# A transformer layer on eight cores: shared score buffers, value products in eights, key spill ahead of the query weights

### What does this kernel compute?

```
h = x + attention(layernorm(x))          # 16 heads of 64, causal, x is 4 x 4096 x 1024
qk = ln @ Wqk + bqk;  v = ln @ Wv + bv
out = softmax(mask(q @ k.T / 8)) @ v
y = h + ffn(layernorm(h))
ffn: a = silu(x @ w1.T * s1) * (x @ w2.T * s2)     # 1024 -> 4096, ternary weights
     a = gelu(a @ h1.T * sh1); a = gelu(a @ h2.T * sh2)   # 4096 -> 4096
     a @ w3.T * s3                                  # 4096 -> 1024
```

### What was edited?

The last two chunks of a pair (128 columns each) write their scores into the free columns of the buffers of the two chunks before them, so that a pair has 8g + 6 steps instead of 8g + 8; one exponential covers both, one mask multiplies both, and VectorE adds the two parts one after the other. There are ten exponential buffers instead of six. Value products go in bursts of eight chunks. The key spill of block 0 is issued ahead of the query weights. In block 0, statistics and transposes of the next block come later. The first group's steps are spread over the slots of blocks 2 to 7 without the three slots from the square root on.

```diff
-NP = 6
+NP = 10
+LUMP = 8
-    ytmp = [sb(f"ytmp{i}", [128, 512], F32) for i in range(2)]
+    ytmp = [sacc[:, i, :] for i in range(2)]
     E_of = lambda g: 8 * g + 8
+    W_of = lambda g: 8 * g + 6
+    rides = lambda g, c: c >= 8 * g + 4
+    close_at = lambda g: 6 if g > 0 else 4
+    tp0 = lambda a: 12 if a == 0 else v0(a) + 3
...
     def first_steps(a, r):
-        done = lambda s: int(68 * min(1.0, max(0.0, (s - 50) / (147 - 50))))
-        return done(before(a) + r + 1) - done(before(a) + r)
+        def place(a, r):
+            n = 0 if a < 2 else 13 * (a - 2) + 8 * ((a - 2) // 2)
+            return n + min(r, v0(a) - 2) + max(0, r - v0(a) - 1)
+        done = lambda a, r: int(52 * min(1.0, max(0.0, (place(a, r) - 8) / (place(NBLK - 1, 12) - 8)))) if a >= 2 else 0
+        return done(a, r + 1) - done(a, r)
...
     def pool(gp):
         for s_, dst, src in ((s_wk, wqk_bf[:, :, 1024:2048], wqk_d[:, 1024:2048]),
-                             (s_wv, wv_bf[:], wv_d),
-                             (s_wq, wqk_bf[:, :, 0:1024], wqk_d[:, 0:1024])):
+                             (s_wv, wv_bf[:], wv_d)):
...
             gp.dma_start(out=k_sp.rearrange("h p s -> p h s")[:, :, a * 512:(a + 1) * 512], in_=kst[:]
                          ).then_inc(s_ksp, 16)
+            if a == 0:
+                for h in range(2):
+                    gp.dma_start(out=wqk_bf[:, :, h * 512:(h + 1) * 512],
+                                 in_=wqk_d.rearrange("(i p) o -> p i o", p=128)[:, :, h * 512:(h + 1) * 512]
+                                 ).then_inc(s_wq[h], 16)
...
         def scores(g, hp, c):
-            for rt in (0, 64):
-                ins = tensor.matmul(sc_buf(m)[:, rt * 8 + aw:rt * 8 + 512],
-                                    keys(n)[rt:rt + 64, c * 128:(c + 1) * 128], qb[rt:rt + 64, hp, aw:512],
-                                    start=True, stop=True)
+            parts = [(c, aw, 512, 0)] + ([(c + 2, 128, 256, 256)] if rides(g, c) else [])
+            for ch, lo, hi, back in parts:
+                for rt in (0, 64):
+                    ins = tensor.matmul(sc_buf(m)[:, rt * 8 + lo:rt * 8 + hi],
+                                        keys(n)[rt:rt + 64, ch * 128:(ch + 1) * 128], qb[rt:rt + 64, hp, lo + back:hi + back],
+                                        start=True, stop=True)
...
-                    if c % 4 == 0:
-                        for j in range(4):
-                            if c > 0:
-                                av(g, hp, c - 4 + j)
-                            elif hp > 0:
-                                av(g, hp - 1, E - 4 + j)
+                    if c == 0 and hp > 0:
+                        for j in range(last, W):
+                            av(g, hp - 1, j)
+                    if c > 0 and c % LUMP == 0:
+                        for j in range(c - LUMP, c):
+                            av(g, hp, j)
...
         for a in range(NBLK):          # VectorE
-                st0 = 3 + 3 * (a % 2)
+                st0 = 9 if a == 0 else 3 + 3 * (a % 2)
...
-                if r == v0(a):
+                if r == (12 if a == 0 else v0(a)):
                     ln_nb(i, rs_n(i))
```

More of the change, by code:

```diff
@@ L155, in _build @@
     E_of = lambda g: 8 * g + 8
+    W_of = lambda g: 8 * g + 6
+    rides = lambda g, c: c >= 8 * g + 4
     pair_n = lambda g, hp: g * 8 + hp
-    chunk_n = lambda g, hp, c: 8 * sum(E_of(i) for i in range(g)) + hp * E_of(g) + c + 1
-    group_end = lambda g: chunk_n(g, 7, E_of(g) - 1)
-    pair_end = lambda n: chunk_n(n // 8, n % 8, E_of(n // 8) - 1)
+    chunk_n = lambda g, hp, c: 8 * sum(W_of(i) for i in range(g)) + hp * W_of(g) + c + 1
+    group_end = lambda g: chunk_n(g, 7, W_of(g) - 1)
+    pair_end = lambda n: chunk_n(n // 8, n % 8, W_of(n // 8) - 1)
+    close_at = lambda g: 6 if g > 0 else 4
     sac_n = lambda g, hp, c: chunk_n(g, hp, 0) - 1 - pair_n(g, hp) + max(c, 1)
@@ L183, in earlier @@
     def earlier(g, hp, c, k):
[L185 to L188, removed]
+        n, c = pair_n(g, hp), c - k
+        while c < 0:
+            n -= 1
+            if n < 0:
+                return None
+            c += W_of(n // 8)
+        return n // 8, n % 8, c
     def steps_at(g, slot):
-        n = 4 * E_of(g) + (3 if g + 1 < NGRP else 0)
+        n = 4 * W_of(g) + (3 if g + 1 < NGRP else 0)
         return (slot + 1) * n // 128 - slot * n // 128
     def first_steps(a, r):
-        done = lambda s: int(68 * min(1.0, max(0.0, (s - 50) / (147 - 50))))
-        return done(before(a) + r + 1) - done(before(a) + r)
+        def place(a, r):
[3 more added lines that the diff above has]
+        return done(a, r + 1) - done(a, r)
     own = lambda g: x_kv.rearrange("(t w p) d -> p t w d", w=2, p=128)[:, 4 * g:4 * g + 4, 0, :]
@@ L227, in first_group @@
             for hp in range(8):
-                for c in range(8):
+                for c in range(W_of(0)):
                     if c == 2 and hp >= 1 and hp + 1 < 8:
@@ L426, in av @@
             if c >= 8 * g:
[L427 to L432, removed]
+                tensor.wait_ge(s_msk, n * 6 + c - 8 * g + 1)
+            parts = [(c, aw, 512, 0)] + ([(c + 2, 128, 256, 256)] if rides(g, c) else [])
+            for ch, lo, hi, back in parts:
+                for pi in range(2):
+                    ins = tensor.matmul(pav[pi * 64:(pi + 1) * 64, lo + back:hi + back],
+                                        values(n)[:, ch * 128 + pi * 64:ch * 128 + (pi + 1) * 64],
+                                        ptb[:, (m - 1) % NP, pi * 512 + lo:pi * 512 + hi],
+                                        start=(ch == 0), stop=(ch == E_of(g) - 1), skip_group_check=True)
             ins.then_inc(s_av, 1)
@@ L453, in attention @@
         def attention(g, k):
-            E = E_of(g)
+            W = W_of(g)
+            last = (W - 1) // LUMP * LUMP
             if g == 0:
@@ L466, in attention @@
                     tensor.wait_ge(s_kld[n % 2], 16 * (n // 2 - 3))
-                for c in range(0, E, k):
-                    if c == 6 and hp > 0:
+                for c in range(0, W, k):
+                    if c == close_at(g) and hp > 0:
                         out_transposes(n - 1)
@@ L473, in attention @@
                         denominators(n - 1)
-                    if c % 4 == 0:
-                        for j in range(4):
-                            if c > 0:
-                                av(g, hp, c - 4 + j)
-                            elif hp > 0:
-                                av(g, hp - 1, E - 4 + j)
+                    if c == 0 and hp > 0:
[4 more added lines that the diff above has]
+                            av(g, hp, j)
                     yield
-            for j in range(4):
-                av(g, 7, E - 4 + j)
+            for j in range(last, W):
+                av(g, 7, j)
             yield
@@ L529, in pe @@
                     lengths(a, 1)
-                if v0(a) + 3 <= r < v0(a) + 7:
-                    t = r - v0(a) - 3
+                if tp0(a) <= r < tp0(a) + 4:
+                    t = r - tp0(a)
                     tensor.wait_ge(s_xf, tr_n(a + 1, t) - 1)
@@ L670, in chunk @@
             vector.wait_ge(s_exp, m)
-            if c >= 8 * g:
-                rel = c - 8 * g
+            if rides(g, c):
+                both = p_[:, :, 128:384].rearrange("p h (k q) -> p h k q", q=128)
+                own_mask = maskt[:, c % 2:c % 2 + 1, :].rearrange("p o (k q) -> p o k q", k=1)
+                vector.tensor_tensor(both, both, own_mask.to_broadcast([128, 2, 2, 128]), ALU.mult).then_inc(s_msk, 1)
+            elif c >= 8 * g:
                 vector.tensor_tensor(p_[:, :, aw:aw + 128], p_[:, :, aw:aw + 128],
-                                     maskt[:, rel % 2:rel % 2 + 1, :].to_broadcast([128, 2, 128]), ALU.mult
+                                     maskt[:, c % 2:c % 2 + 1, :].to_broadcast([128, 2, 128]), ALU.mult
                                      ).then_inc(s_msk, 1)
@@ L678, in chunk @@
                 vector.tensor_tensor(sacc[:], halves(ptb[:, (m - 2) % NP, :]), p_, ALU.add).then_inc(s_sac, 1)
+            elif rides(g, c):
+                vector.tensor_tensor(sacc[:, :, aw:512], sacc[:, :, aw:512], p_[:, :, aw:512], ALU.add)
+                vector.drain()
+                vector.tensor_tensor(sacc[:, :, 384:512], sacc[:, :, 384:512], p_[:, :, 128:256], ALU.add
+                                     ).then_inc(s_sac, 1)
             elif c > 1:
@@ L716, in attention @@
                         chunk(g, hp, c + j)
-                    if c + k == E:
+                    if c + k == W:
                         vector.drain()
@@ L736, in y_out @@
                 vector.wait_ge(s_mm3, mm3_n(b, half * 4 + 3, t))
-                vector.tensor_tensor(ytmp[t % 2][:], acc3[t], s3b[:, half * 512:(half + 1) * 512], ALU.mult
+                vector.tensor_tensor(ytmp[t % 2], acc3[t], s3b[:, half * 512:(half + 1) * 512], ALU.mult
                                      ).then_inc(s_yt, 1)
```

(10 more changed lines are left out.)

### Where does the old version spend its time?

How to read it: one execution, slowest core, us unless ns; L and a number is a source line. 1 busy time by engine, 2 the same in 40 slices (tenths; PEclk the granted TensorE clock), 3 DMA queues, 4 the chain that set the end, 5 groups by cost and what they waited for, 6 DMA issues and landing times.

```text
span 3165.9 us, 44747 instructions; the slowest of 8 cores (3159.7 to 3165.9 us)
## 1 busy us (share of the span) xinstructions
PE 3113.3 (98%) x16226; PEld 1354.0 (43%) x16226; DVE 1105.5 (35%) x1576; ACT 1568.3 (50%) x1709; POOL 158.8 (5%) x186
## 2 busy tenths in 40 slices
PE   6989999999999999999999999999999999999999
PEld 2434444444444444444444444444444444444444
DVE  3477611333333213444444214555555410000001
ACT  2454435666665236767776137777777422101010
POOL 2332300000000000000000000000000000000000
PEclk9999999999999999999999999999999999999999
DMA  9634274444445543444445643344443444444444
GB/s 193 182 100 122 81 227 140 145 160 147 147 156 177 199 148 134 159 140 140 141 141 175 207 164 128 138 158 160 134 147 119 136 162 156 148 158 147 159 146 146
DMA packets 82802, 480.23 MB, mean 152 GB/s; under 512 B 8864, under 2 KB 15264, under 8 KB 34464
## 3 DMA queue, kind: packets, MB, share of 16 engines
q1 hardware_dynamic: 60864, 396.63, 37.6%
q0 software_dynamic: 21728, 80.75, 8.6%
HBM read 454.27 MB, written 29.36 MB: 153 GB/s over the span
## 4 chain that ended last, share of the span: by engine, by line
PE 96%; DMA 2%; ACT 1%; DVE 1%; issue 1%; DVEq 0%; POOL 0%; SPq 0%; ACTq 0%; POOLq 0%
PE pf L580 57%; PE psc L559 14%; PE psc L411 5%; PE pav L429 4%; PE pf L602 3%; PE psc L602 3%; PE pf L506 2%; PE pf L521 2%; PE pk L506 1%; PE pf L514 1%; DMA k_sp<-kst 1%; PE pk L521 1%; DMA wring<-wall 0%; PE pz L442 0%; PE pk L514 0%
## 5 line engine op out<-in xcount | busy, mean ns | idle before, releaser
L580 PE MATMUL pf<-bbuf,wring 128*128 128x512 bf16 x4096 | 910.2, 379 | 0.0
L580 PE MATMUL pf<-abuf,wring 128*128 128x512 bf16 x4096 | 909.9, 379 | 0.0
L680 DVE TENSOR_TENSOR sacc<-sacc,ptb 128x1024 f32<-128x1024 f32 (+3 forms) x576 | 604.6, 1050 | 410.1 <-ACT ptb L867 370.2
L867 ACT ACTIVATE ptb<-psc,mbp 128x1024 bf16<-128x1024 f32 (+3 forms) x640 | 599.4, 983 | 193.5 <-PE psc L411 184.4
L580 PEld LDWEIGHTS pf<-abuf,wring 128*128 128x128 bf16 x4096 | 388.6, 98 | 495.5 <-issue 44.2
L580 PEld LDWEIGHTS pf<-bbuf,wring 128*128 128x128 bf16 x4096 | 388.9, 98 | 492.9 <-issue 42.2
L559 PE MATMUL psc<-xn_fm,wring 128*128 128x512 bf16 x2048 | 442.9, 379 | 1.8 <-DVE vst L791 1.1
L867 ACT ACT_TABLE_LOAD x194 | 248.9, 1283 | 164.4 <-PE psc L411 160.5
L929 ACT ACT_TABLE_LOAD x190 | 243.8, 1283 | 154.8 <-PE pf L580 152.3
L559 PEld LDWEIGHTS psc<-xn_fm,wring 128*128 128x128 bf16 x2048 | 200.2, 98 | 243.8 <-issue 2.8
L919 ACT ACTIVATE ptb<-psc,c_s 128x512 bf16<-128x512 f32 x128 | 88.0, 687 | 267.1 <-PE psc L559 267.1
(11 more groups left out here) (89 smaller groups left out, 1459.1 us busy)
## 6 DMA issues: line engine op xcount, KB each, us to landing
wring<-wall SPq DMA_DIRECT2D x352, 1024.0 KB, 5.0
xr<-x_kv SPq DMA_DIRECT2D x32, 512.0 KB, 8.8
k_sp<-kst POOLq DMA_DIRECT2D x8, 1024.0 KB, 5.1
v_sp<-vst POOLq DMA_DIRECT2D x8, 1024.0 KB, 5.9
kb<-k_sp POOLq DMA_DIRECT2D x8, 1024.0 KB, 6.9
vb<-v_sp POOLq DMA_DIRECT2D x8, 1024.0 KB, 8.0
xr<-x_kv POOLq DMA_DIRECT2D x3, 2048.0 KB, 14.0
kb<-k_sp POOLq DMA_DIRECT2D x8, 768.0 KB, 5.9
```

The source lines that it names most:

```text
L580: ins = tensor.matmul(pf[oc % 2][:], wt[:, ic, :], src[:, ic, :], start=(ic == 0), stop=(ic == 31))
L680: vector.tensor_tensor(sacc[:, :, aw:512], sacc[:, :, aw:512], p_[:, :, aw:512], ALU.add).then_inc(s_sac, 1)
L867: scalar.activation(halves(ptb[:, (m - 1) % NP, :])[:, :, aw:512], halves(sc_buf(m)[:])[:, :, aw:512], AF.Exp, scale=0.125, bias=mbp[:, n: ...
```

### How long did it take before?

| what | value |
|---|---|
| median of 3 runs | 3168.2 us (3167.91 to 3172.14) |
| the profiled execution's own time | 3167.4 us |
| its span, slowest core | 3165.9 us |
| spans of the eight cores | 3159.7 to 3165.9 us |
| TensorE matmul busy | 3113.3 us, 98% |
| ScalarE busy | 1568.3 us, 50% |
| VectorE busy | 1105.5 us, 35% |
| GpSimd busy | 158.8 us, 5% |
| TensorE busy, 0 to 150 us of the span | 120.77 us, granted clock 0.95 |
| TensorE busy, 150 to 330 us | 167.81 us, granted clock 0.97 |
| TensorE busy, 800 to 1400 us | 598.44 us, granted clock 1.00 |

### Did it help?

Run time went down by 0.57%.

| | before | after |
|---|---|---|
| median | 3168.05 us | 3150.85 us |
| profiled span, slowest core | 3165.9 us | 3149.4 us |
| granted clock, by core | 0.996 to 0.997 | 0.997 to 0.998 |

The ratio is 0.9943, with a 95% interval of 0.9923 to 0.9962: the kernel is faster by 17.2 us. Executions in which one die ran slower at a lower granted clock are left out of all times and comparisons.

What follows compares the result with a forecast made beforehand. TensorE, busy for 98% of the span, was taken to bound the kernel everywhere. Terms of 9 + 7 + 10 + 4 = 30 us, with 2 held back, led to a forecast of 3138 us, range 3124 to 3153.

Steps and rivals of the forecast that it cites:

- 2 held back: Whole kernel: 2 us kept back from the 30 us sum for waits that bigger bursts bring.
- the length of the value bursts: Value products: a burst costs some 0.13 us whatever its width; 80 of 160 bursts go, 10 us.
- Fewer score insertions: Score insertions: 0.1 us for each; 24 double and 16 single ones go, 4 us.
- The key spill ahead of the query weights: First block: TensorE's 7.53 us wait and slow products after it go, about 9 us; query weights should land in time.
- No attention around the norm's square root: First-group attention: waits of 5.05, 1.80 and 1.60 us with slow products behind; about 7 us of waits and clock return.
- The strongest way to the other side: TensorE waits for ScalarE's evictions and DMA, at slow clock; gain eaten, end near 3178 us; chance of slower 0.03.

### Why was the prediction right, and where it was wrong?

The forecast was 3138 us in a range of 3124 to 3153, faster with a chance of 0.93; 3150.85 us came out. Direction and range held, but of 30 us forecast 17 came, and two of the four terms failed, so the result lies only 2 us inside the range: that it does is owed to the width of the range as much as to the sum. The sum does not give the forecast either: 3168 less 30, with 2 held back, is 3140 and not 3138.

- **The main cause of the measured gain is the length of the value bursts.** A burst is the run of value products of several chunks that stands between the products of the layers. The step said that each burst costs about 0.13 us whatever its width, so that 80 fewer give 10 us. With bursts of four chunks put back alone the changed kernel took 3162.0 us, 11.2 us more than 3150.85; with bursts of eight chunks alone put into the kernel before, 8.4 us of its time went (3160.7 against 3169.1 us). So the step was right in mechanism, and its 10 us lie between the two. The Trainium skill, "TensorEngine Tiling (Array Packing)", section "Key Properties", says that changing the tiling mode drains TensorE. Scores here use the two row halves of the array, values its two column halves and the feed-forward products the whole of it; the trace agrees in so far as the extra is the same 0.1 us for wide and narrow products. That it is a drain no run here shows.
- **Fewer score insertions (40 of them, 0.1 us each), forecast at 4 us: held in the feed-forward stage.** Two score insertions of chunks with 256 and 128 columns took 0.32 and 0.22 us in the kernel before; the shared one took 0.43 us for the same columns. With bursts of four chunks, what is left of the change shortened the feed-forward stage by 3.6 us, of which 24 insertions at 0.1 us explain 2.4. The 1.6 us forecast for the 16 insertions of the first group were not measured by themselves.
- **The key spill ahead of the query weights, forecast at 9 us: this step failed.** It said that without the wait of 7.53 us for the key staging tile and the slow products behind it 9 us go, and that a stall before the delayed transposes of block 1's norm, about as long as the one before block 0's fifth value product, would take that one's place. The stretch from the first key product to block 1's first query product went only from 60.9 to 60.1 us. Two stalls stood where one was expected: 3.54 us for the first value eviction, as before, and then 5.67 us for the transposes. VectorE could not evict before the bias rows landed at 46 us, and the change puts block 1's statistics behind that eviction instead of in the time spent waiting. With the norm at its old place the kernel took 3143.2 us (7.7 less); with the bias rows loaded ahead of block 1's tiles 3142.94 and 3144.59 us; with the spill put back behind the weights 3151.7 us, no different from the changed kernel within the scatter. The mechanism of the spill was read rightly, and it is worth its 9 us (the stretch is 51.3 us with the norm at its old place), but not together with the late norm. In the kernel before, on core 4, the eviction at 46.00 us comes right behind the norm's last step with no idle time, so that the wait for the bias rows is hidden there. Two things could have told of it: the code issues that load behind block 1's tiles, and on core 2 of the kernel before VectorE does wait for it, 0.45 us after the norm's last step:

```profile
46.96 0.69 DVE L791 TENSOR_TENSOR vst<-pk,bvb_t 128x512 bf16<-128x512 f32 x1 [0.45 <-DMA bvb_t<-bvb]
```

- **No attention around the norm's square root, forecast at 7 us: this step failed.** It took waits that vanish for time that is won: the waits of 5.05, 1.80 and 1.60 us would go, and nothing would come for them. The waits of TensorE for exponentials fell from 11.3 to 3.1 us in first-group attention, but its transposes then waited 12.7 us for VectorE instead of 2.0, and the stretch shrank from 286.4 to 284.4 us. Of these 2.0 us the 8 fewer bursts make 1.0 (with bursts of four chunks it took 285.4 us), and 16 fewer insertions at 0.1 us would make 1.6, so nothing is left for the square root. With the steps spread over all slots again the kernel took 3151.1 us, the same.
- The strongest way to the other side, that TensorE waits at the slow clock for late query weights and for ScalarE, did not come about: with the norm early the first query product of block 1 ran at 73.77 us without a wait. Longer bursts did bring waits for ScalarE, 1.6 us in the feed-forward stage of the changed kernel (2.5 us against 0.9).

The sum as it came out, in medians over the cores: 0.8 us up to the query products, 2.0 us in first-group attention, 13.6 us in the feed-forward stage, less 0.5 us by which the first key product starts later. That is the 16.0 us between the median spans (3163.5 and 3147.5 us). The rest up to the 17.2 us is that the slowest core had been further from the median (3165.9 us against 3163.5) than it is now (3149.4 against 3147.5), and the scatter of single executions.

### What carries over to other kernels?

Where TensorE is the limit, look at what each interruption of a long run of products costs, from start to start of the pieces beside it. Here it was a fixed 0.1 us or so for each insertion of another kind of product, so fewer and longer bursts paid, while ScalarE's work, 31 us less, had held TensorE up for only 0.9 us of the feed-forward stage before. When a wait is to be taken away, ask of every other thing moved with it whether it now stands behind a slower transfer in the same in-order engine: an idle engine that waits for one load is a free place for other work, and moving that work behind the wait loses it. And judge a schedule by the length of the stretch, not by the waits of one pair of engines.

### What did the runs show of the hardware?

- The fixed cost of a burst came out at 0.14 us in the changed kernel (10.0 us of the feed-forward stage for 72 bursts), a little more than the 0.12 us that the starts of the pieces beside it give. In the kernel before the same 72 bursts gave 6.5 us, with 3.1 us more of waits for ScalarE in it.
- After a wait the next products can run at the lower of the clock's two levels (1.2 GHz of 2.4): on core 4 of the kernel before eight products took 3.57 us after 7.53 us of idle time, at a granted clock of 0.50, where eight take 1.89 us at full clock. Whether they do cannot be told from the length of a short wait. On core 4 eight products took 1.89 us after 3.54 us of idle time in the changed kernel (granted clock 1.00), but 3.57 us after 3.83 us in the kernel before and also after 3.39 us in the changed kernel with the spill put back (0.50 in both). So the slow products behind a stall of this length are not a sure part of what its removal gives back.
